# Rounding the first two weight panels of the time mix on other engines, the key panel in two halves

**Trace summary.** How to read it: one execution, slowest core, us unless ns; L and a number is a source line. 1 busy time by engine, 2 the same in 40 slices (tenths; PEclk the granted TensorE clock), 3 DMA queues, 4 the chain that set the end, 5 groups by cost and what they waited for, 6 DMA issues and landing times.

```text
span 404.5 us, 5130 instructions; the slowest of 8 cores (400.9 to 404.5 us)
## 1 busy us (share of the span) xinstructions
PE 369.2 (91%) x1810; PEld 273.0 (67%) x1810; DVE 319.1 (79%) x567; ACT 227.6 (56%) x425; POOL 112.1 (28%) x121
## 2 busy tenths in 40 slices
PE   0589899999999999999999989989899689989995
PEld 0457688888888647778888868857676358644542
DVE  5899999893999996995849156888899885888662
ACT  4475999665644404757525076515679951455571
POOL 1001125040113343000040000029689861712221
PEclk9999999999999999999999999999999999999999
DMA  8966208943008330738770999802635561000001
GB/s 172 294 184 184 79 2 232 323 141 104 0 11 252 104 103 2 207 76 256 172 251 23 279 294 285 296 18 71 242 118 194 148 199 70 1 2 0 28 26 52
DMA packets 27784, 55.58 MB, mean 137 GB/s; under 512 B 1264, under 2 KB 1648, under 8 KB 27760
## 3 DMA queue, kind: packets, MB, share of 16 engines
q1 hardware_dynamic: 27760, 55.27, 46.2%
HBM read 54.22 MB, written 1.05 MB: 137 GB/s over the span
## 4 chain that ended last, share of the span: by engine, by line
PE 53%; DVE 18%; DMA 12%; issue 8%; ACT 6%; POOL 2%; SPq 1%; POOLq 0%; DVEq 0%; ACTq 0%
PE ps L1650 10%; PE ps L1993 5%; DMA raw<-in_w_down 5%; PE ps L1720 4%; PE ps L1811 4%; PE ps L1634 4%; PE ps L1639 4%; PE ps L1635 4%; PE ps L1881 3%; PE ps L1856 3%; DMA raw<-in_w_key 2%; DMA raw<-in_w_o 2%; DVE w_lo L1103 2%; PE ps L1815 2%; DMA raw<-in_w_gate 2%
## 5 line engine op out<-in xcount | busy, mean ns | idle before, releaser
L1103 DVE TENSOR_TENSOR w_lo<-raw,w_hi 128x2048 fp32r<-128x2048 f32 x15 | 34.3, 2285 | 7.6 <-ACT w_hi L744 7.6
L1634 PE MATMUL ps<-tm_x_hi,w_hi 128*128 128x512 f32 x80 | 32.0, 400 | 1.2 <-ACT tm_x_hi L788 1.2
L823 ACT ACTIVATE raw<-raw 128x2048 f32<-128x2048 f32 x12 | 23.0, 1916 | 16.1 <-DMA raw<-in_w_down 15.9
L744 ACT ACTIVATE w_hi<-raw 128x2048 fp32r<-128x2048 f32 x14 | 26.8, 1923 | 9.1 <-DMA raw<-in_w_key 3.2
L1635 PE MATMUL ps<-tm_x_hi,w_lo 128*128 128x512 f32 x80 | 31.6, 395 | 0.0
L1811 PE MATMUL ps<-cm_x_hi,w_hi 128*128 128x512 f32 x64 | 25.4, 398 | 2.1 <-DVE cm_rl L1340 2.1
L979 ACT ACTIVATE xa_E<-ps,nm 128x128 f32<-128x128 f32 x64 | 22.9, 398 | 6.1 <-DVE nm L1463 6.1
L1881 PE MATMUL ps<-w_hi,cm_k_hi 128*128 128x512 f32 x64 | 25.0, 390 | 0.0
L1811 PE MATMUL ps<-cm_x_hi,w_lo 128*128 128x512 f32 x64 | 25.0, 390 | 0.0
L1881 PE MATMUL ps<-w_lo,cm_k_hi 128*128 128x512 f32 x64 | 24.9, 389 | 0.0
L1881 PE MATMUL ps<-w_hi,cm_k_lo 128*128 128x512 f32 x64 | 24.9, 389 | 0.0
(11 more groups left out here) (252 smaller groups left out, 1052.1 us busy)
## 6 DMA issues: line engine op xcount, KB each, us to landing
raw<-in_w_gate SPq DMA_DIRECT2D x8, 1024.0 KB, 7.6
raw<-in_w_up SPq DMA_DIRECT2D x8, 1024.0 KB, 6.4
raw<-in_w_down SPq DMA_DIRECT2D x8, 1024.0 KB, 7.6
raw<-in_w_key SPq DMA_DIRECT2D x5, 1024.0 KB, 8.7
raw<-in_w_value SPq DMA_DIRECT2D x5, 1024.0 KB, 7.8
tm_xi<-in_x SPq DMA_DIRECT2D x2, 1024.0 KB, 13.3
raw<-in_w_q SPq DMA_DIRECT2D x2, 1024.0 KB, 7.2
raw<-in_w_o SPq DMA_DIRECT2D x2, 1024.0 KB, 8.1
```

The lines of the kernel that those rows point to most:

```text
L744: s.activation(w_hi[n % RING][:, :, :], raw[home[i]][:, :, :], ACT.Copy).then_inc(hi_done, 1)
L823: s.activation(w, w, ACT.Abs, accum_out=sums[:, i // NI, i % NI:i % NI + 1]).then_inc(mag_done, 1)
L1103: v.tensor_tensor(w_lo[n % RING][:, :, :], raw[home[i]][:, :, :], w_hi[n % RING][:, :, :].bitcast(F32), ALU.subtract).then_inc(lo_done, 1)
L1634: mm(out[:, 0:N[c]], w_hi[i][:, k, cols], xh[k], start=k == 0, stop=False)
```

**Starting point.**

| | before |
|---|---|
| timed runs, us | 406.63, 418.64 (median 412.64) |
| profiled execution, us | 406.29 |
| its span, slowest core, us | 404.5 (all cores 400.9 to 404.5) |
| PE (TensorE) busy | 369.2 us, 91% |
| DVE (VectorE) busy | 319.1 us, 79% |
| ACT (ScalarE) busy | 227.6 us, 56% |
| POOL (GpSimd) busy | 112.1 us, 28% |

**Task.**

```python
h = rmsnorm(x, ln1_w)              # x is the layer-normed input
sh = shift(h)                      # one token back
xk = h * time_mix_k + sh * (1 - time_mix_k)
xv = h * time_mix_v + sh * (1 - time_mix_v)
k = xk @ W_key                     # (tokens, 512) @ (512, 512)
v = xv @ W_value
wkv = wkv_scan(k, v, w, u)         # recurrence over the tokens
x = x + (r * wkv) @ W_out
```

**Modification.** The key panel is loaded by two DMAs of half a panel each. ScalarE rounds each half as it lands, and VectorE subtracts by halves. ScalarE does the first three parts ahead of the first high, and the fourth part behind it. GpSimd copies the value panel into its high part (rounding it) once it has landed; ScalarE no longer does that. The semaphore counts follow.

```diff
@@ -502,6 +504,10 @@
                     else:
                         sp.wait_ge(quant_done, n0 + 1)
                 src = source[n] if kind == "w" else ff_panel(n)
+                if i == 0:
+                    sp.dma_start(raw[home[i]][:, 0:KT // 2, :], src[:, 0:KT // 2, :]).then_inc(first_half_in, 16)
+                    sp.dma_start(raw[home[i]][:, KT // 2:KT, :], src[:, KT // 2:KT, :]).then_inc(raw_in[home[i]], 16)
+                    return
                 sp.dma_start(raw[home[i]][:, :, :], src).then_inc(raw_in[home[i]], 16)
 
             def load_plain(n):
@@ -620,6 +626,8 @@
                     g.tensor_tensor(y, y, den[h][:, m, 0:N[c]], ALU.mult).then_inc(y_done, 1)
 
             tm_scales(0)
+            pool.wait_ge(raw_in[home[1]], 16)
+            g.tensor_copy(w_hi[V][:, :, :], raw[home[1]][:, :, :]).then_inc(second_hi, 1)
             tm_scales(1)
             for c in range(CHUNKS):
                 nxt, then, own = c + 1, c + 2, c >= PRE
@@ -743,6 +751,14 @@
                     act.wait_ge(*panel_used[n - RING])
                 s.activation(w_hi[n % RING][:, :, :], raw[home[i]][:, :, :], ACT.Copy).then_inc(hi_done, 1)
 
+            def first_weight_high():
+
+                act.wait_ge(first_half_in, 16)
+                w = raw[home[0]]
+                s.activation(w_hi[K][:, 0:KT // 2, :], w[:, 0:KT // 2, :], ACT.Copy).then_inc(first_hi, 1)
+                act.wait_ge(raw_in[home[0]], 16)
+                s.activation(w_hi[K][:, KT // 2:KT, :], w[:, KT // 2:KT, :], ACT.Copy).then_inc(first_hi, 1)
+
             def tm_normalise(c):
                 act.wait_ge(scale_done, c + 1)
                 for i, tile in enumerate(TILES[c]):
@@ -823,15 +839,17 @@
                 s.activation(w, w, ACT.Abs, accum_out=sums[:, i // NI, i % NI:i % NI + 1]).then_inc(mag_done, 1)
 
             act.wait_ge(tables_done, 4)
-            for k in range(KT + 1):
-                if k < KT:
-                    act.wait_ge(T_done, k + 1)
-                    tm_part(0, k)
-                if k >= 1:
-                    act.wait_ge(mx_done, k)
-                    tm_high(0, k - 1)
+            first_weight_high()
+            for k in range(KT - 1):
+                act.wait_ge(T_done, k + 1)
+                tm_part(0, k)
+            for k in range(KT):
+                act.wait_ge(mx_done, k + 1)
+                tm_high(0, k)
+                if k == 0:
+                    act.wait_ge(T_done, KT)
+                    tm_part(0, KT - 1)
             tm_parts(0)
-            weight_high(V)
             tm_highs(0, 1)
             mags = iter(range(MAGS_TM))
             for c in range(PRE):
@@ -1095,11 +1113,16 @@
                 i = raw_at[("w", n)]
                 if n == K:
 
-                    dve.wait_ge(raw_in[home[i]], 16 * loads[i])
-                    v.tensor_copy(w_hi[K][:, :, :], raw[home[i]][:, :, :]).then_inc(first_hi, 1)
-                    dve.wait_ge(first_hi, 1)
+                    for half, signal in enumerate((first_half_lo, lo_done)):
+                        ks = slice(half * KT // 2, (half + 1) * KT // 2)
+                        dve.wait_ge(first_hi, half + 1)
+                        v.tensor_tensor(w_lo[K][:, ks, :], raw[home[i]][:, ks, :], w_hi[K][:, ks, :].bitcast(F32),
+                                        ALU.subtract).then_inc(signal, 1)
+                    return
+                if n == V:
+                    dve.wait_ge(second_hi, 1)
                 else:
-                    dve.wait_ge(hi_done, place_in_order[n])
+                    dve.wait_ge(hi_done, place_in_order[n] - 1)
                 v.tensor_tensor(w_lo[n % RING][:, :, :], raw[home[i]][:, :, :],
                                 w_hi[n % RING][:, :, :].bitcast(F32), ALU.subtract).then_inc(lo_done, 1)
 
@@ -1652,6 +1675,7 @@
 
             def tm_first_keys():
 
+                pe.wait_ge(first_half_lo, 1)
                 pe.wait_ge(lo_done, K + 1)
                 xh, xl = ([x_part(b, 0, 0, k) for k in range(KT)] for b in (x_hi, x_lo))
                 for k in range(KT):
@@ -1670,6 +1694,7 @@
             def tm_first_values():
 
                 xh, xl = ([x_part(b, 0, 1, k) for k in range(KT)] for b in (x_hi, x_lo))
+                pe.wait_ge(second_hi, 1)
                 for k in range(KT):
                     pe.wait_ge(xhi_done, KT + k + 1)
                     for m in range(2):
```

More of the change, by code:

```diff
@@ L344, in build_program @@
     first_hi, hi_done, lo_done = sem("first_hi"), sem("hi_done"), sem("lo_done")
+    first_half_in, first_half_lo = sem("first_half_in"), sem("first_half_lo")
+    second_hi = sem("second_hi")
     mag_done, total_done, mean_done = sem("mag_done"), sem("total_done"), sem("mean_done")
```

**Outcome.** The edit hardly moved the run time (-0.28%).

| | before | after |
|---|---|---|
| shortest timed run, us | 405.85 | 404.61 |
| ratio of the times, 95% interval | | 0.9972, 0.9962 to 0.9982 |
| profiled execution, us | 406.29 | 405.46 |
| span, slowest core, us (range of the cores) | 404.5 (400.9 to 404.5) | 403.6 (399.5 to 403.6) |
| busy PE, DVE, ACT, POOL, us | 369.2, 319.1, 227.6, 112.1 | 370.3, 319.0, 228.3, 114.5 |

In some executions of either kernel a die is granted a lower TensorE clock and the time is above 416 us; these are left out of the ratio.

What follows compares the result with a forecast made beforehand. The prediction took a VectorE chain starting at the key panel's landing to bound the time mix's head. Mixes ending 2.1 us sooner gave 406.6 - 2.1 = 404.5 us; it predicted 404.6 us, likely 402.4 to 409.5.

Steps and rivals of the forecast that it cites:

- What bound the head: Head of the time mix: VectorE chain from the key panel's landing, rounding 1.24 us, subtraction 2.29 us, then spread mixes.
- The subtraction's new end: Key panel on VectorE: both halves subtracted by about 15.2 us instead of 16.47, with ScalarE rounding.
- The fourth mix: End of VectorE's first mixes: waits only for its transposes and a 0.68 us part, ending near 18.1, not 20.26 us.
- GpSimd's rounding of the value panel: Value panel: GpSimd needs 2 to 4 us, ready before 21 us; removing ScalarE's 1.92 us gains nothing more.
- the way to a slower kernel: Split delays the key panel while GpSimd stretches VectorE's subtractions: 1.5 to 2 us more than won, near 408.5 us.
- From the head to the whole: Behind the head: later transfers start at a buffer's release, so most of the 2.1 us should last.
- Two loads instead of one: Key panel's load: second half lands near 12.9 us; ScalarE rounds it while VectorE subtracts the first in about 1.15 us.

**Why the prediction was right, and where its sum was too large.**

**Main cause.** The kernel is 1.1 us shorter (ratio 0.9972, 0.9962 to 0.9982) because the chain through VectorE at the start of the time mix is 1.7 us shorter on six of eight cores: from the start of the tokens' normalisation to the start of the value panel's subtraction (the head) it took 14.25 us before and 12.55 after. Two edits make it. With only ScalarE's new order (three parts, its scalings of the transposed tokens, ahead of the first high, its rounding of a mix) it took 13.15 us; with only the key panel rounded on ScalarE and subtracted by halves, 13.05 us. Alone they save 1.1 and 1.2 us, together 1.7. The forecast time, 404.6 us, stands beside a shortest run of 404.61 by luck: it starts from a run of 406.63 us where the shortest before is 405.85, and takes off a gain of 2.1 us where 1.1 was measured.

**What bound the head** was named rightly: the rounding (1.22 us) and the subtraction (2.29 us) of the key panel on VectorE, ahead of its mixes, and the mixes' waits for ScalarE's alternation. The Trainium skill ("VectorE: DVE Perf Modes", "Why `tensor_tensor` can't do 2×_2P or 4×") says that a copy can use both read ports for one tensor and a two-tensor operation can't; the rows agree, with 1.22 us for the cast and 2.29 us for the subtraction of the same 2048 elements. So what left VectorE was the cheap one of the two passes.

**The subtraction's new end** was forecast 4.2 us after the normalisation starts and came at 4.19. The reason given was half right: the second half was put at 12.9 us, but on core 4 ScalarE had both halves rounded by 13.0 us, so VectorE never waited for one. A half takes ScalarE 1.06 us and not the 0.96 of the forecast, which costs nothing on such a core.

**The fourth mix** is the step that was mis-sized. The forecast put its end 2.1 us earlier, waiting only for the transposes and one part; it came 1.7 us earlier. Two things make up the difference. The kernel before was read on a core where VectorE's rounding began 0.15 us late, so its mixes ended 9.31 us after the normalisation began where most cores have 9.16. And the fourth part also waits for the first high, which stands behind the third part, and that for the third group of transposes: the mixes end 7.46 us in, and not 7.15. On core 3 the last transposes were done early, the 16 taking 3.26 us and not 3.65, and the mixes ended at 7.45 us all the same: the fourth mix did not wait for its own transposes, as the forecast had it, but for the first high and the fourth part, which ScalarE does behind its third part. The pace of the earlier groups does count. The same 16 transposes take 1.91 us later in the kernel. With idle TensorE kept busy ahead of them they took 2.0 to 2.9 us on six cores, and the mixes then ended 6.87 us in; on the two cores where they stayed at 3.6 and 3.7 us the mixes ended at 7.35 and 7.40. So after the change it is the pace of the transposes and ScalarE's order that bind, and VectorE's panel work has about 0.5 us of slack.

**GpSimd's rounding of the value panel** was forecast to bring nothing, as ScalarE's 1.92 us stood beside VectorE's chain. With the value panel put back on ScalarE the head was 12.55 us again. The pass took 1.89 us on seven cores and 2.18 on one, and stretched nothing: VectorE's rows beside it kept their lengths on both. That was one half of the way to a slower kernel that the forecast named; the other, a key panel delayed by the split, isn't borne out either, as the paragraph on the two loads tells.

**From the head to the whole.** It was forecast that most of it would last, because later loads start at the release of a buffer. It does: a subtraction near 148 us starts 137.4 us after the normalisation on six cores before, and 135.7 to 135.8 us after it on five cores after, so these keep the whole 1.7 us. The slowest cores of the two traces differ by 1.35 us in that stretch, less 0.3 us further on, and 0.78 us the other way in when their tokens landed. Averaged over the eight cores of each trace, the head fell by 1.6 us and the span by 1.4. What lowers that to about 1.1 on the slowest core was not isolated by a run; the traces show two losses and a spread. On two of eight cores the first half of the key panel was late and the head gained only 0.9 and 1.05 us (13.35 and 13.20 us against 14.25). Before, VectorE was free for the rounding only 1.83 us after the normalisation began, which hid a landing up to then. Now VectorE waits unless the first half is in about 0.8 us after it (1.83 less ScalarE's 1.06); the one-load kernel shows that 1.25 us still costs nothing in the head. The slowest core of the trace after had none of this: its head was 12.55 us, and it lost 0.3 us further on, where TensorE's slow pace at the start lasted longest (below). Behind 218 us the cores differ by up to 3 us from one another, which decides which core is the slowest.

**Two loads instead of one** were taken for part of the gain. With the panel in one load, still rounded and subtracted by halves, six of eight cores kept 12.55 us. The split of the transfer brought nothing that can be seen. It isn't seen to delay the panel either: ScalarE could start on it 2.2 and 1.8 us after the normalisation on the two late cores with one load, and 2.0 and 1.8 us after it with two.

**What to carry to other kernels.**

When an engine's program order is the chain, look at both its own passes and the holes that a partner's order makes in it: here a reorder on ScalarE, with no work removed, gave as much as taking 1.2 us of work off VectorE, and the two overlapped. Before adding the gains of two edits, ask what stands at the joint once both are in; a third pace (here the transposes) had been hidden right behind. Read such a stretch relative to an event on the same core, and on all cores: the landing of the first loads moves the absolute times by 1.0 us between the cores before and 1.3 after, which is as much as the gain.

**What was not expected.**

- **TensorE's pace at the start differs from core to core.** Before, on core 7, the first key matmuls followed each other at 0.23 us from 17.94 us on; on the other seven cores of that trace at 0.43 us until some time between 21 and 23 us. The granted clock reads 1.00 in these windows in both kernels, so the pace has to be read from the rows. In the kernel with 44 transposes ahead the record does show it. Windows of TensorE, core 0: stretch, length, busy time (count), granted clock, DMA share, GB/s:

```profile
6.00:10.00 4.00, 3.98 (x28) 1.00 1.06 305
10.00:13.50 3.50, 0.00 (x0) 1.00 1.12 340
13.50:16.50 3.00, 2.72 (x16) 0.70 0.80 246
16.50:21.00 4.50, 3.69 (x9) 0.50 0.74 186
21.00:25.00 4.00, 4.00 (x18) 0.94 0.93 259
```

  After 3.6 us without work the clock fell to its lower level (0.50, 1.2 GHz) in the course of the real transposes, and was back at the upper one in the last stretch. The Trainium skill ("TensorE: Matmul & The Clock Gate", "What's actually happening") describes the lower level as the default that activity releases. The trace agrees: the level came back while TensorE worked on the first key matmuls, which follow each other at 0.43 us at first and at 0.23 us from 21.6 us on.

- **A long slow stretch takes back some of the gain.** In the three kernels with a head of 12.55 us (the change, the value panel back on ScalarE, the key panel in one load), the subtraction near 148 us started 135.7 to 135.8 us after the normalisation on the thirteen cores with that head where at most eight of TensorE's first matmuls came at intervals of 0.43 us. With nine or ten such intervals it was 135.9 to 136.1 us (five cores, the slowest core of the changed kernel among them), and with eleven 136.2 (one core). No run isolates this. The kernel before shows no such loss: a core with nine intervals and one with none each took as long from the head's end to that subtraction, 123.2 us.

- **A shorter head need not shorten the kernel.** With TensorE kept busy the head was 0.6 us shorter still than in the changed kernel, and the kernel won 0.6 us over before where the change alone won 1.1, with intervals that overlap (0.9973 to 0.9996 and 0.9962 to 0.9982 of the time before). In its trace, core 0 was at 0.66 of the clock in one later stretch:

```profile
290.00:295.00 5.00, 4.62 (x26) 0.66 0.01 5
```

  and the last part of its span, behind the subtraction near 273 us, took 130.3 us where no core of the change's trace has more than 128.8. A stretch of this kind stands in two kernels without work ahead of the transposes. With ScalarE's order alone, core 0 was at 0.79 of the clock between 234 and 242 us, and with the value panel back on ScalarE core 4 was (same columns as above):

```profile
234.00:242.00 8.00, 5.38 (x17) 0.79 0.90 252
```

  TensorE waited 2.0 and 2.6 us in these windows, and the way from the subtraction at 218 us to the next took 59.1 and 59.7 us. So the busier start isn't needed for it. Whether it has a part in the stretch at 290 us stays open.

- **The cores differ in the second half by more than the change is worth.** The way from the subtraction at 218 us to the one at 275 us took 55.2 us on the best cores of both traces, and 55.4 to 56.9 on the others; the rest took 127.4 us on the best and 128.1 to 128.9 on the others. On every core with 56.1 us or more TensorE waited 0.6 to 1.3 us between 235 and 238 us, and on no other. Before, four 1024 KB loads of the MLP's down weights that run at that time took 13.6 to 15.2 us on those cores (median of each) and 12.4 to 13.3 on the others, and two of them lie on the chain that ended last on core 7. That a slow load causes the wait was not tried. In both kernels the slowest core was one with both delays, so a change in the first 25 us is measured under a spread of over 3 us between cores.
